# Row maxima of attention scores from 32-row products of the leading parts

**Profiler page.** How to read it: one execution, slowest core, us unless ns; L and a number is a source line. 1 busy time by engine, 2 the same in 40 slices (tenths; PEclk the granted TensorE clock), 3 DMA queues, 4 the chain that set the end, 5 groups by cost and what they waited for, 6 DMA issues and landing times. The chain is left out here.

```text
span 2082.0 us, 34203 instructions
## 1 busy us (share of the span) xinstructions
PE 1814.8 (87%) x11250; PEld 1252.6 (60%) x11250; DVE 1187.3 (57%) x2084; ACT 741.7 (36%) x1180; POOL 756.0 (36%) x616
## 2 busy tenths in 40 slices
PE   5999999998999999998685899999979999999700
PEld 3644446443644446444354788888879999999600
DVE  4677347663667447773476554555455555555366
ACT  2123521245123521245233212221146666666311
POOL 4101530035100440035253232111067766677475
PEclk7979999899979999799885999999999999999855
DMA  4500022000500013000521110102067777777265
GB/s 139 123 22 6 7 64 67 21 7 12 122 22 7 7 43 87 22 6 7 163 91 52 37 31 15 30 15 57 11 201 240 233 234 245 245 232 232 97 197 171
DMA packets 116550, 188.30 MB, mean 90 GB/s; under 512 B 13648, under 2 KB 73936, under 8 KB 116176
## 3 DMA queue, kind: packets, MB, share of 16 engines
q1 hardware_dynamic: 95360, 130.77, 22.2%
q0 software_dynamic: 12288, 33.60, 5.1%
q10 hardware_dynamic: 8784, 22.42, 2.8%
HBM read 131.63 MB, written 29.69 MB: 77 GB/s over the span
## 5 line engine op out<-in xcount | busy, mean ns | idle before, releaser
L671 DVE TENSOR_REDUCE tops<-mx 128x1 f32<-128x512 f32 (+3 forms) x640 | 371.1, 607 | 136.8 <-PE mx L485 73.4
L630 ACT ACTIVATE probs<-st 128x1024 f32<-128x1024 f32 (+3 forms) x320 | 272.8, 894 | 406.0 <-PE st L504 215.5
L380 POOL TENSOR_TENSOR work<-work,probs 128x1024 f32<-128x1024 f32 (+4 forms) x56 | 184.3, 3291 | 603.9 <-ACT probs L630 602.6
L482 PE MATMUL mx<-stack_k,stack_q 96*128 96x512 f32 (+3 forms) x640 | 280.4, 472 | 8.0 <-DVE tops L671 2.3
L504 PE MATMUL st<-stack_q,stack_k 98*128 98x512 f32 (+3 forms) x640 | 223.0, 421 | 11.4 <-ACT probs L630 10.7
L482 PEld LDWEIGHTS mx<-stack_k,stack_q 96*128 96x128 f32 x640 | 129.1, 204 | 132.6 <-DVE tops L671 94.7
L524 PE MATMUL pv<-probs,v_g 128*32 128x256 f32 (+3 forms) x2176 | 168.7, 401 | 18.0 <-DVE ctx L705 10.1
L504 PEld LDWEIGHTS st<-stack_q,stack_k 98*128 98x128 f32 x640 | 121.5, 202 | 78.8 <-ACT probs L630 45.9
L1446 PE MATMUL e_gu<-e_xgT,e_wg 128*128 128x256 f32 (+1 forms) x1152 | 152.4, 282 | 6.0 <-POOL e_wu L1411 6.0
L1446 PEld LDWEIGHTS e_gu<-e_xgT,e_wg 128*128 128x128 f32 (+1 forms) x1152 | 144.9, 181 | 9.1 <-issue 6.3
L1446 PE MATMUL e_gu<-e_xgT,e_wu 128*128 128x256 f32 (+1 forms) x1152 | 150.3, 279 | 0.0
(11 more groups left out here) (188 smaller groups left out, 2828.1 us busy)
## 6 DMA issues: line engine op xcount, KB each, us to landing
e_wg_raw<-in_w_gate SPq DMA_DIRECT2D x32, 704.0 KB, 4.4
e_wu_raw<-in_w_up SPq DMA_DIRECT2D x32, 704.0 KB, 5.8
y_scratch<-e_y ACTq DMA_DIRECT2D x32, 512.0 KB, 6.3
e_wd_raw<-in_w_down SPq DMA_DIRECT2D x31, 512.0 KB, 4.9
stack_q<-hilo_q SPq DMA_DIRECT2D x96, 128.0 KB, 2.3
stack_k<-hilo_k SPq DMA_DIRECT2D x96, 128.0 KB, 2.4
e_wd_raw<-in_w_down SPq DMA_DIRECT2D x32, 192.0 KB, 6.0
a_x<-in_x SPq DMA_DIRECT2D x16, 256.0 KB, 3.5
```

The lines of the kernel that those rows point to most:

```text
L380: eng.tensor_tensor(own, own, probs[s % 2][:, heads, q0:QC], ALU.add).then_inc(summed[by], 1)
L482: last = pe.matmul(mx[:, use % 2, 0:w], stack[0][j][0:M_ROW, qt * P:(qt + 1) * P], stack[1][j][0:M_ROW, kc * QC:kc * QC + w], start=True, ...
L630: act.activation(probs[s % 2][:, heads, q0:QC], st[:, heads, q0:QC], ACT.Exp, scale=scale).then_inc(exp_done, 1)
L671: dve.tensor_reduce(tops[:, qt, j, kc:kc + 1], mx[:, state["use"] % 2, 0:w], AX.X, ALU.max).then_inc(mx_free, 1)
```

**Old kernel.**

| | us |
|---|---|
| median of the timed runs | 2080.19 |
| span of the profiled execution | 2082.0 |
| PE busy in it | 1814.8 (87%) |
| PEld (weight loads) busy | 1252.6 (60%) |
| DVE busy | 1187.3 (57%) |
| ACT busy | 741.7 (36%) |
| POOL busy | 756.0 (36%) |

**Reference program.**

```python
q = _rope(q)
k = _rope(k)
scores = jnp.einsum('bhqd,bhkd->bhqk', q, k) * SCALE
tok_mask = _token_mask(Tc)
scores = jnp.where(tok_mask[None, None], scores, -jnp.inf)
attn = jax.nn.softmax(scores, axis=-1)
ctx = jnp.einsum('bhqk,bhkd->bhqd', attn, v)
```

**Change tried.** A maxima unit multiplies the leading parts alone, 32 rows, read from the split tile, where head j lies on partitions 32j to 32j+31, in place of the 96 stacked rows. The product that adds the block mask on the diagonal has 32 rows too, and its two constant tiles carry one set row for each head. The maxima now wait for all splits of the group, and the first scores of a half of the queries wait for the stacks.

```diff
-            setup.link(pool.memset(first_half[0:1, 0:HALF], 1.0))
+            for j in range(HG):
+                row = slice(j * D, j * D + 1)
+                setup.link(pool.memset(first_half[row, 0:HALF], 1.0))
+                setup.link(pool.memset(second_big[row, HALF:P], BIG))
             setup.link(pool.memset(second_half[0:1, HALF:P], 1.0))
             setup.link(pool.memset(first_big[0:1, 0:HALF], BIG))
-            setup.link(pool.memset(second_big[0:1, HALF:P], BIG))
...
-                    last = pe.matmul(mx[:, use % 2, 0:w], stack[0][j][0:M_ROW, qt * P:(qt + 1) * P],
-                                     stack[1][j][0:M_ROW, kc * QC:kc * QC + w], start=True, stop=not diagonal)
+                    rows = slice(j * D, (j + 1) * D)
+                    last = pe.matmul(mx[:, use % 2, 0:w], hilo[0][rows, 0, qt * P:(qt + 1) * P],
+                                     hilo[1][rows, 0, kc * QC:kc * QC + w], start=True, stop=not diagonal)
                     if diagonal:
-                        last = pe.matmul(mx[:, use % 2, w - P:w], first_half[:], second_big[:],
+                        last = pe.matmul(mx[:, use % 2, w - P:w], first_half[rows, :], second_big[rows, :],
                                          start=False, stop=True)
...
                         pe.wait_ge(max_rows_in, g * (64 * NQ) + (64 * (qc + 1) + 1))
+                        if qc in (0, 2):
+                            pe.wait_ge(stack_in[qc // 2], g * HALF_IN + (HALF_IN + 1))
...
-                pe.wait_ge(stack_in[0], g * HALF_IN + (HALF_IN + 1))
-                pe.wait_ge(masks_set, 9 + HG)
+                pe.wait_ge(split_done, g * n_rope + n_rope)
+                pe.wait_ge(masks_set, 7 + 3 * HG)
...
-                        if (qc, *at) == (2, 0):
-                            pe.wait_ge(stack_in[1], g * HALF_IN + (HALF_IN + 1))
```

**After the run.** Run time went up by 12.0%.

The changed kernel takes 2349.69 us (median of 4 runs, 2319.48 to 2360.37) against 2081.38 us before (4 runs); the ratio is 1.1204, 95% interval 1.1143 to 1.1265. It is slower by 12%, about 250 us (0.1204 x 2081). Its executions lie further apart than those of before, and the longer they are the lower is their mean granted clock (0.821 in the shortest, 0.803 in the longest); the ratio leaves the two longest out, and the profile is that of the shortest, with a span of 2317.7 us.

The account below looks back on a forecast made before the run. TensorE, near fully busy, was taken to set attention's pace. Per group, 20 + 1 - 9 = 12 us, 48 us in four, taken as 40 us because some hides in waits: 2120 us predicted, range 2050 to 2165.

Parts of the forecast that it names:

- the prediction's sum: Per head group in attention: 20 us for shape changes plus 1 us of waiting minus 9 us for pairs, net 12 us.
- should stream no faster: Maxima products keep their columns, so one alone with 32 rows should take as long as with 96: no saving.
- The changes of shape: Between maxima products and TensorE's other products: about 130 more changes of array shape per group at 0.15 us, 20 us.
- Pairs that run together: Neighbouring maxima products on different array rows may overlap: 45 pairs per head group, about 0.2 us each, 9 us saved.
- The new wait: A group's first maxima product must wait for the last split, from 317.46 to 318.56 us: 1.1 us added.
- The strongest way to the other side: On TensorE, row shapes change without a drain, only pair overlap remains: about 2048 us; faster by over 0.2% given 0.27.

**Why the prediction was wrong.**

**The main cause** is TensorE's clock. In the three stages of the second head group that hold the maxima the granted clock fell from 0.93, 0.77 and 1.00 to 0.56, 0.58 and 0.52, and everything that TensorE does there became slower, the untouched score and value products too. Of the 250 us by which the kernel grew, the changes of array shape alone cost about 48 us, as the kernel before with such changes added and its 96-row products kept showed (2130.3 us, clock unchanged). The other 200 us came with the lower clock, at which the changes of shape are dearer too. The profiled executions agree: from first to last maxima product the four groups took 551.9 us together before, 603.5 us with the changes of shape alone and 773.7 us in the changed kernel, 52 us and then 170 us more. The clock stood at its lower level for 96, 99 and 546 us of these; by estimate, 447 us more at half the clock cost at most half as much, 223 us, and so leave room for the 170.

**That the 32-row shape is what costs** was shown by putting the height back alone: with all 128 rows read from the same split tile, the same waits and the same masks, the kernel took 2072.6 us.

**The step that failed:** the prediction's sum, pairs saved against changes of shape added, had no term for the clock. It said that a 32-row product alone "should stream no faster" than a 96-row one, which holds at full clock (a length of 0.50 us against 0.47 us for 512 columns), and then took the pace of everything else as that of before. The runs showed in its place that the lower clock came with the 32-row shape and cost about 200 of the 250 us. The trace of before gave a warning that it did not use: the clock row of its page has sevens and an eight where the maxima of each head group stand, and in the second group the clock fell to 0.50 at 357 us and came back only near 380 us.

**The changes of shape** were foreseen rightly in kind and nearly in size. About 130 more per group were estimated, 118 were counted; 0.15 us was the price used, 0.11 to 0.18 us was read at full clock and 0.29 us at the lower one. The 20 us a group forecast for them compare with 12 us (48 us in four) in the kernel before with such changes added. The Trainium skill, TensorEngine Tiling (Array Packing), Key Properties, says that a change of tiling mode drains TensorE; the trace agrees, with weight loads idle for 0.25 us at full clock and 0.44 us at the lower one.

**Pairs that run together** were credited with 36 us in four groups, 45 pairs a group at 0.2 us, a price drawn from a spacing of 0.32 us that is between a maxima and a score product. They exist: in each group 26 or 27 pairs of neighbouring maxima products start within 0.05 us of each other. With all heads' 32-row products on the same rows none do, and neighbours of 512 columns start 0.34 us apart at full clock and 0.59 us at the lower level (medians). So there are fewer pairs than forecast and each is worth more; 27 times 0.34 us are 9 us a group by estimate, the size forecast, by luck. With all heads on the same rows the kernel took 2378.7 us, about 50 us more than the change, but its clock differs as well, so what the pairs save in the whole time stays rough.

**The new wait** for the splits was forecast at 1.1 us a group and measured as 3.9 us in four, 1.0 us at most: right. The record of it in the second group's timeline after the change, where the first maxima product idled 0.98 us for the split:

```profile
369.39 0.33 PE L485 MATMUL mx<-hilo_k,hilo_q 32*128 32x128 f32 x2 [0.98 <-DVE hilo_k L666]
```

**The strongest way to the other side**, shape changes without a drain and 2048 us, did not come: the empty stretches are in the records. Where short products add no change of shape (32 rows only between products of 32 columns), the kernel took 2071.1 us, no faster than the full height.

**What stays open** is why the clock fell. Neither half of the change lowered it alone as far as it was tried: changes of shape with tall products left it as it was, and short products in places that add no change, only 49 of 160, left it at the lower level for 61 us of the four groups, between the 41 us of full height and the 96 us of before. Both together, with all 160 products of a group at 32 rows or at 64, lowered it. Whether the share of short products counts or their meeting with added changes was not separated. Nor does the order of the products decide it alone: the four groups run the same list, and the 64-row kernel was at the lower level for 31 us of one and 125 us of another. Full-height products added among the short ones cut the time at the lower level from 546 to 338 us, to 48 and 41 us in the third and fourth group, and yet the kernel took 2381 us in place of the 2190 to 2270 us forecast: those two groups, mostly at full clock, were still 50 us longer than before, and the first two had 125 us each at the lower level.

**What to carry to other kernels.**

Before cutting the rows of a product, look at what stands beside it in TensorE's order: here short products among tall ones cost an empty stretch at each border, and many of them together with these borders brought down the clock of everything around them. Read the granted clock by stage, not its mean, before and after, and in every repetition of the same work, not in one; and look whether untouched products became longer. Here the score products went from a mean of 421 ns to 524 ns, and the lower clock behind that was the larger part of the loss. If only part of the rows is needed, 65 rows cost here what 96 cost, 64 cost 7% more, and all 128, read from the split tile, were 0.5% faster.

**What the runs showed of the hardware that was not expected.**

- One row fewer, 64 in place of 65, cost 147 us (2229.4 against 2082.3 us).
- The clock stayed at its lower level while TensorE was busy without a gap: in the second group's stage 3, 96.00 of 96.00 us busy at a granted clock of 0.52, with one short rise between 512 and 518 us (0.78 in that window). It came back in the changed kernel at 445 to 446 us, after a run of value and denominator products without maxima between them, and at 582 us, when the maxima were done.
- Maxima products over all 128 rows of the split tile, in place of 96 stacked rows, made the kernel 0.5% faster (ratio 0.9953), with a clock of 0.88 in place of 0.77 in the second group's stage 2, and 10 us in place of 24 us at the lower level in each of the four groups. What raised it there was not tested.
- Groups that run the same list of products agreed to within 3 us in their time at the lower clock with 65 rows or more throughout, and differed by up to 94 us with 64 rows (31 to 125 us).
